# Projections moved behind the raw scores, and two small operations of a normalisation moved to GpSimd

## The chip, the cores and the metric

The kernel runs on one core of one Trainium2 chip. Its engines work side by side, each through its own queue in order, and wait for each other by semaphores: TensorE (PE in the profile; its weight loads are PEld), VectorE (DVE), ScalarE (ACT), GpSimd (POOL) and SyncE (SP), which issues most DMAs. TensorE and the vector engines meet in PSUM, which has 8 banks. The metric is the time of one execution on the device, in microseconds, lower is better; the number compared is the median of several runs.

## The reference

Sixteen batches of 256 tokens with 128 features go through one block of cross-attention and one mixture of experts:

```python
x = x + xattn(layernorm(x), ctx, ctx, Wq, Wk, Wv, Wo)   # 16 heads of 8, 64 context rows a batch
x = x + ffn(layernorm(x), ...)                          # 2 shared experts, 8 routed ones, the best 2 a token
...
scores = einsum('bhqd,bhkd->bhqk', q, k) / sqrt(8)
attn = softmax(scores, axis=1)                          # over the heads, not over the context
```

What matters for the change is the first line: the softmax runs over the 16 heads, so for each query and context row it needs a maximum and a sum over 16 values that lie in the free dimension. The second normalisation follows the attention; its inverse deviation is made with Newton steps.

## The kernel before

The kernel has three parts: a start (loads, keys, values, the first normalisation), the attention, and the experts. The change lies in the attention, which takes 27 to 154 us of the profiled execution.

The sixteen batches are taken in eight pairs, and each pair in two halves of its queries: sixteen units, u = 0 to 15, written out in four groups of four (`four_units(n)`, u = 4n + k). Unit u works on pair u // 2. One function `four_units` stands in the queue of each engine, and the order of the calls in it is that engine's order. For a unit:

- PE makes the raw scores of all heads in four PSUM banks (`raw_scores`, L1294). DVE takes the maximum over the heads (`max_heads`, L875). PE subtracts it in place, with a matmul by a negative identity (`minus_max`, L1303; it waits for `max_ready`). ACT takes exponentials in two halves (`exps`, L631). The next unit's raw scores use the same four banks and wait for these exponentials.
- A unit later DVE sums over the heads (`sum_heads`, L880) and takes the reciprocal (L883), and POOL multiplies (`normalise`, L425).
- Two units later PE multiplies with the values (`weighted_values`, L1313) and ACT copies the result (`copy_o`). Three units later PE projects it (`project_out`, L1325), and DVE adds it to X (`add_attention`, L887).

Laid between these, in units 0 to 6, is the rest of the prologue, one pair of batches in each unit: `prologue_rest(u)` projects the queries of pair u + 1 (`project_q`, L1260) and transposes the normalised rows of pair u + 2 (`transposes`, L1251). From pair 2 on all projections go to one bank, 7, and all transpositions to bank 6. ACT takes the high half of a projected q (`high_q`, L573), DVE the low half (`low_q`, L817), and both go through memory to be spread over the partitions. A projection may overwrite the bank once the low half of the pair before it is taken:

```python
def project_q(pair):
    pe.wait_ge(xnT_ready, pair + 1)
    if pair > 1:
        pe.wait_ge(qlo_ready, pair)
```

DVE's order in a unit, which the change leaves as it is but for two operations of `deviation_seed`, is:

```python
max_heads(u, k)
...
if k == 3 and not first:
    deviation_seed(n - 1, not second)
...
sum_heads(u - 1, (k - 1) % 4)
if second or first and k > 1:
    low_q(u)
...
add_attention(u - 3, (k + 1) % 2, 2 * n + (k - 3) // 2)
```

The second normalisation of two pairs goes on beside this in each group from the second on: DVE's `pair_stats` (L851, L856) in units with k = 1 and 2, the seed of an inverse square root in the unit with k = 3 (`deviation_seed`, L865 to L870), three Newton steps of four operations each on POOL (`inverse_deviation`, L438), the normalised rows on ACT (L643, L647), their low half on POOL (`ffn_inputs`, L449), and from the third group on the transposition of both halves on PE (`ffn_transposes`, L1372) with the copy on ACT (`copy_x2`, L661), in units with k = 1 and 2. `keep_going` issues matmuls whose result nobody reads.

Of the kernel before, what the change touches and what calls it, by code (L numbers as in the profile page):

```python
# [28 lines left out]
ALU = mybir.AluOpType  # L29
# [4 lines left out]
P = 128  # L34
# [4 lines left out]
PAIRS = B // 2  # L39
TILES = B * S // P  # L40
TP = TILES // PAIRS
# [6 lines left out]
W_SCALE = 64.0  # L48
# [8 lines left out]
NGRP = P // GRP  # L57
# [4 lines left out]
WEIGHT_UNITS = ((), ((3, 0),), ((3, 1),), ((3, 2),), ((3, 3),), ((3, 4), (3, 5)), ((4, 0), (4, 1)), ((4, 2), (4, 3)))  # L62
LN2_STEPS = 5
QUARTER = 4
BASICS, BUILT = 6, 22
SKIP = 1 << 20
NBANK = 8
BANK = 512
# [2 lines left out]
def xattn_moe_kernel(nc, x, ctx_t, wq_t, wk_t, wv_t, wo_t, cent_t, rbias, wfc_t, wproj_t, out, gathered, results):  # L71
    with ExitStack() as stack:
        def sb(name, shape, dt=F32):
            return stack.enter_context(nc.sbuf_tensor(name, shape, dt))

        def sem(name):
            return stack.enter_context(nc.semaphore(name))
# [28 lines left out]
        rstd2p1 = sb("rstd2p1", [P, 2 * TP])  # L106
        half_var, neg_mean = sb("half_var", [P, 2 * TP]), sb("neg_mean", [P, 2 * TP])
        shift2 = sb("shift2", [P, 2 * TP])
        consts = sb("consts", [P, 3, 2 * TP])
        xs = sb("xs", [P, TILES, ROW], F16)  # L110
        Mx = sb("Mx", [P, 2, P], BF16)
        Z = sb("Z", [P, 2, P])
# [117 lines left out]

        xn2_ready, x2_added, t2_ready, hi_ready, lo_ready, x2_ready = (
            sem(n) for n in ("xn2_ready", "x2_added", "t2_ready", "hi_ready", "lo_ready", "x2_ready"))
        ln2_step, seed_ready, newton_step, rstd2_ready = (
            sem(n) for n in ("ln2_step", "seed_ready", "newton_step", "rstd2_ready"))

# [121 lines left out]
        def _(pool):  # L357
# [3 lines left out]
            def then(ins):  # L361

                built[0] += 1
                ins.then_inc(masks, 1)
                pool.wait_ge(masks, built[0])
# [12 lines left out]
                then(g.memset(consts[:, i], value))  # L378
            for j in range(2):
                then(g.memset(vPad[j][:], 0.0))  # L380
            then(g.memset(consts[:, 2], W_SCALE))
            then(g.iota(iota8[:], [[-1, EXPERTS]], base=EXPERTS, channel_multiplier=0,
                        allow_small_or_imprecise_dtypes=True))
            then(g.memset(ident16[:], 0.0))
# [43 lines left out]
            def inverse_deviation(n):  # L428

                pool.wait_ge(seed_ready, n + 1)  # L430
                y, z = rstd2[:], newton[:]
                ops = [(z, y, y, ALU.mult), (z, z, half_var[:], ALU.mult), (z, z, consts[:, 0], ALU.add),
                       (y, y, z, ALU.mult)] * 3
                ops += [(rstd2p1[:], y, consts[:, 1], ALU.add), (shift2[:], y, neg_mean[:], ALU.mult)]
                for i, (o, a, b, op) in enumerate(ops):
                    if i == len(ops) - 2 and n:
                        pool.wait_ge(x2_added, 2 * n)
                    ins = g.tensor_tensor(o, a, b, op)  # L438
                    if i < len(ops) - 1:
                        ins.then_inc(newton_step, 1)  # L440
                        pool.wait_ge(newton_step, n * (len(ops) - 1) + i + 1)
                    else:
                        ins.then_inc(rstd2_ready, 1)
# [74 lines left out]
        def _(act):  # L518
# [140 lines left out]
            def copy_x2(pair):  # L659
                act.wait_ge(t2_ready, pair + 1)  # L660
                s.activation(x2[:, :, bass.ds(pair * BANK, BANK)], t2_ps, ACT.Copy).then_inc(x2_ready, 1)  # L661

            def four_units(n, first=False, second=False, third=False, last=False):
                for k in range(4):
                    u = 4 * n + k
                    if first and k == 3:
                        act.wait_ge(low_ready[0], 4)
                    exps(u, k, not first)
                    if not (first and k < 2):
                        if not first:  # L670
                            act.wait_ge(y_ready, u - 3)
                        copy_o(u - 2, k)
                    if first or second:
                        prologue_rest(u)
                    if k == 0 and not (first or second):
                        second_norm(n - 2, 1, not third)
                    if k == 1 and not first:
                        spread_v(1, 2 * n + 1)
                    if k in (1, 2) and not (first or second):
                        add_norm(n - 2, k - 1)  # L680
                        if third and k == 1:
                            act.wait_ge(low_ready[4], 4)
                        copy_x2(2 * n - 5 + k)
                    if k == 3 and not last:
                        spread_v(0, 2 * n + 2)
                if second:
                    act.wait_ge(low_ready[3], 6)
                if not first:
                    second_norm(n - 1, 0, not second)
# [80 lines left out]
        def _(dve):  # L770
# [88 lines left out]
            def deviation_seed(n, again):  # L859

                if again:
                    dve.wait_ge(xn2_ready, 2 * n)
                    dve.sem_inc(own_waits, 1)
                dve.wait_ge(ln2_step, LN2_STEPS * n + 4)
                v.tensor_scalar(var2[:], mv2[:, :, 1], EPS, None, ALU.add).then_inc(ln2_step, 1)  # L865
                dve.wait_ge(ln2_step, LN2_STEPS * n + 5)

                v.tensor_scalar(half_var[:], var2[:], -0.5, None, ALU.mult)
                v.tensor_scalar(neg_mean[:], mv2[:, :, 0], -1.0, None, ALU.mult)
                v.tensor_scalar(rstd2[:].bitcast(I32), var2[:].bitcast(I32), -0.5, float(0x5f3759df),  # L870
                                ALU.mult, ALU.add).then_inc(seed_ready, 1)

# [336 lines left out]
        def _(pe):  # L1209
# [123 lines left out]
            def four_units(n, first=False, inputs=False):  # L1333
                for k in range(4):
                    u = 4 * n + k
                    if k % 2 == 0:
                        pe.wait_ge(q_loaded[2 * n + k // 2], 64)
                    raw_scores(u, k, 2 * n + k // 2, first and k == 0)
                    if first and k < 3:
                        keep_going(6)  # L1340
                    if first and k == 3:
                        pe.wait_ge(wo_loaded, 16 * 4 * NGRP)
                    if not (first and k < 3):
                        project_out(u - 3, (k - 3) % 4, first and k == 3)
                    values = not (first and k < 2)
                    if values:
                        if k % 2 == 0:
                            pe.wait_ge(vPad_ready, 2 * n + k // 2)
                        if first and k == 3:
                            pe.wait_ge(oT_ready, 1)  # L1350
                    minus_max(u, k)
                    if values:
                        for half in range(2):
                            weighted_values(u - 2, (k - 2) % 4, half)
                    if u < 2 * 4:
                        prologue_rest(u)
                    if n == 2 and k == 1:
                        pe.wait_ge(qlo_ready, PAIRS)
                    if k in (1, 2) and inputs:
                        ffn_transposes(2 * n - 5 + k, n > 2 or k > 1)  # L1360

            def ffn_transposes(pair, again):
                if pair < LATE:
# [224 lines left out]
```

## Time and profile before

| | |
|---|---|
| median of 3 runs | 427.99 us (426.9 to 429.43) |
| the profiled execution | 429.59 us |
| its span in the trace | 427.8 us |
| mean granted TensorE clock | 0.913 |
| busy: PE, PEld, DVE, ACT, POOL | 75%, 58%, 73%, 66%, 63% |
| DMA | 36.17 MB, 85 GB/s over the span |
| chain that ended last | PE 37%, DVE 23%, issue 16%, POOL 13%, DMA 5%, ACT 3% |

The span is what the trace covers; the execution's own time has some 1.8 us around it. The chain that ended last is followed back from the last instruction, at each step to what released it. A granted clock of 1.00 is 2.4 GHz, 0.50 is 1.2 GHz.

### The profile page before, as it was taken

What the parts mean: (1) busy time and instruction counts of PE and PEld (TensorE: products, weight loads), DVE (VectorE), ACT (ScalarE), POOL (GpSimd) and SP (SyncE); (2) the same over time, 40 slices, a digit from 0 to 9 for tenths busy, and PEclk for the clock granted to TensorE, in tenths of its full rate; (3) what the DMA queues carried; (4) which work ended last, traced back from release to release, by engine and by line L of the source; (5) the groups of instructions that cost most, each with busy time, mean ns of one, the idle gap of its engine ahead of it and who ended that gap; (6) DMA issues with size and microseconds to landing.
All of it is one profiled execution on the core that took longest, in us unless ns stands there. A gap on an engine that the chain in (4) does not pass through costs nothing.

```text
span 427.8 us, 12009 instructions
## 1 busy us (share of the span) xinstructions
PE 322.3 (75%) x4112; PEld 249.5 (58%) x4113; DVE 312.5 (73%) x628; ACT 282.2 (66%) x530; POOL 269.3 (63%) x274
## 2 busy tenths in 40 slices
PE   5776866666666476879985999789999999999400
PEld 1564444434444363656653766669898998999300
DVE  4889577897999958984869664646666676776257
ACT  3878686778587645458865588547676676767165
POOL 6436647789787890377677772507777777777700
PEclk9999699979999957889999799969999999999955
DMA  8962223230000000011111430131332323231087
GB/s 273 298 228 120 74 75 100 87 90 25 2 2 2 2 2 0 20 49 54 40 49 52 135 71 14 39 100 51 94 91 67 101 71 80 77 96 54 10 321 268
DMA packets 28892, 36.17 MB, mean 85 GB/s; under 512 B 4900, under 2 KB 23975, under 8 KB 28336
## 3 DMA queue, kind: packets, MB, share of 16 engines
q1 hardware_dynamic: 24304, 27.13, 20.9%
q0 software_dynamic: 4544, 8.44, 6.2%
q8 instruction: 29, 0.48, 0.5%
q14 instruction: 15, 0.12, 0.1%
HBM read 21.74 MB, written 14.72 MB: 85 GB/s over the span
## 4 chain that ended last, share of the span: by engine, by line
PE 37%; DVE 23%; issue 16%; POOL 13%; DMA 5%; ACT 3%; SPq 1%; POOLq 1%; DVEq 0%; ACTq 0%
DVE Z L880 5%; POOL results L505 5%; POOL E L425 4%; PE banks L1501 3%; PE banks L1516 3%; PE banks L1502 3%; PE banks L1515 3%; PE banks L1503 3%; DVE E L954 3%; PE banks L1433 3%; PE banks L1517 3%; PE banks L1435 2%; PE banks L1437 2%; DVE Mx L875 2%; PE banks L1417 2%
## 5 line engine op out<-in xcount | busy, mean ns | idle before, releaser
L505 POOL DMA_INDIRECT results<-E,qRep x78 | 86.2, 1105 | 44.1 <-issue 27.0
L495 POOL DMA_INDIRECT gathered<-xs,slot x64 | 65.9, 1030 | 46.5 <-issue 18.6
L425 POOL TENSOR_TENSOR E<-E,rZ 128x1024 f32<-128x1024 f32 x32 | 68.3, 2156 | 22.8 <-DVE rZ L883 22.8
L1171 DVE TENSOR_TENSOR E<-hid,E 128x512 f16<-128x512 f32 x78 | 54.1, 693 | 37.8 <-ACT E L747 37.5
L745 ACT ACTIVATE hid<-banks 128x512 f32<-128x512 f32 x78 | 46.8, 600 | 43.7 <-PE banks L1503 25.3
L954 DVE TENSOR_TENSOR E<-hid,E 128x512 f16<-128x512 f32 x64 | 46.2, 735 | 19.1 <-ACT E L708 18.5
L1433 PE MATMUL banks<-wprojL,E 128*128 128x128 f16 x256 | 48.8, 227 | 14.3 <-DVE E L954 14.3
L707 ACT ACTIVATE hid<-banks 128x512 f32<-128x512 f32 x64 | 38.7, 605 | 31.3 <-PE banks L1419 30.1
L1515 PE MATMUL banks<-wprojL,E 128*128 x312 | 56.2, 219 | 1.7 <-issue 0.9
L1517 PE MATMUL banks<-wprojH,E 128*128 x312 | 55.7, 219 | 0.0
L1516 PE MATMUL banks<-wprojH,E 128*128 x312 | 55.6, 219 | 0.0
L1435 PE MATMUL banks<-wprojH,E 128*128 128x128 f16 x256 | 48.6, 226 | 0.0
L1437 PE MATMUL banks<-wprojH,E 128*128 128x128 f16 x256 | 48.6, 226 | 0.0
L747 ACT ACTIVATE E<-banks 128x512 f16<-128x512 f32 x78 | 47.1, 603 | 0.0
L875 DVE TENSOR_REDUCE Mx<-banks 128x128 bf16<-128x2048 f32 x16 | 36.5, 2282 | 14.1 <-PE banks L1294 14.0
L631 ACT ACTIVATE E<-banks 128x1024 f32<-128x1024 f32 x32 | 33.2, 1098 | 19.1 <-PE banks L1303 19.1
L1501 PE MATMUL banks<-qRep,wfcH 128*128 128x256 f16 x156 | 43.5, 279 | 0.5 <-issue 0.3
L1503 PE MATMUL banks<-qRep,wfcH 128*128 128x256 f16 x156 | 43.4, 278 | 0.0
L1502 PE MATMUL banks<-qRep,wfcL 128*128 128x256 f16 x156 | 43.4, 278 | 0.0
L1433 PEld LDWEIGHTS banks<-wprojL,E 128*128 128x128 f16 x256 | 25.9, 101 | 27.4 <-DVE E L954 22.2
L708 ACT ACTIVATE E<-banks 128x512 f16<-128x512 f32 x64 | 38.5, 602 | 0.0
L880 DVE TENSOR_REDUCE Z<-E 128x128 f32<-128x2048 f32 x16 | 36.4, 2276 | 0.0
(206 smaller groups left out, 831.2 us busy)
## 6 DMA issues: line engine op xcount, KB each, us to landing
qRep<-gathered SPq DMA_DIRECT2D x39, 129.0 KB, 2.3
qRep<-q_rows SPq DMA_DIRECT2D x32, 128.0 KB, 2.5
qRep<-results SPq DMA_DIRECT2D x8, 512.0 KB, 7.2
X<-in_x SPq DMA_DIRECT2D x4, 512.0 KB, 6.0
q_rows<-qRep SPq DMA_DIRECT2D x8, 256.0 KB, 2.1
out<-X SPq DMA_DIRECT2D x8, 256.0 KB, 4.1
xs<-in_wproj_t SPq DMA_DIRECT2D x1, 1536.0 KB, 6.6
results<-E,qRep POOLq DMA_INDIRECT x78
```

Of the source, the lines that this page charges most:

```text
L425: g.tensor_tensor(heads, heads, rZ[:, k % 2, :].unsqueeze(1).unsqueeze(3).broadcast_to([P, HH // 2, P, 2]), ALU.mult).then_inc(attn_ready, 1)
L495: g.indirect_dma_start(out=gathered, out_offset=bass.IndirectOffsetOnAxis(ap=slot[:, k, i:i + 1], axis=0), in_=xs[:, i, :], in_offset=None ...
L505: g.indirect_dma_start(out=results, out_offset=bass.IndirectOffsetOnAxis(ap=xg[:, k, h, 2 * D:ROW].bitcast(I32), axis=0), in_=yg[:, k, h, ...
L880: v.tensor_reduce(Z[:, k % 2, :], E[:, k].rearrange("p g q o -> p q g o"), AX_XY, ALU.add).then_inc(z_ready, 1)
L954: v.tensor_tensor(hidL[:, i % 2, c], hid[:, c], hidH[:, i % 2, c], ALU.subtract).then_inc(hlo_ready, 1)
L1433: t.matmul(o, hidH[:, e, c, tok], wprojL[:, e, f], start=(e == 0 and c == 0 and q == 0), stop=False, skip_group_check=True)
L1435: t.matmul(o, hidH[:, e, c, tok], wprojH[:, e, f], start=False, stop=False, skip_group_check=True)
L1437: last_product = t.matmul(o, hidL[:, e, c, tok], wprojH[:, e, f], start=False, stop=(e == 1 and c == FC - 1), skip_group_check=True)
L1501: t.matmul(o, wfcH[:, e, f], xgT[:, j, 1], start=True, stop=False)
L1515: t.matmul(o, gH[:, j, c, tok], wprojL[:, e, f], start=(c == 0), stop=False)
L1516: t.matmul(o, gH[:, j, c, tok], wprojH[:, e, f], start=False, stop=False)
L1517: last = t.matmul(o, gL[:, j, c, tok], wprojH[:, e, f], start=False, stop=(c == FC - 1))
```

## The change

`prologue_rest(u)` moves on PE from the end of a unit to just behind its raw scores. In units 3 to 7 the output projection moves from ahead of `minus_max` to behind it. Fourteen of the eighteen matmuls of `keep_going` in units 0 to 2 go. The transpositions for the experts move from the end of the units with k = 1 and 2 to behind the raw scores of the units with k = 2 and 3, and ACT's copies of them move to the same units. The half variance (times -0.5) and the negative mean of the second normalisation are no longer made by DVE ahead of the seed, but by POOL behind it, with two more constants; POOL waits for both before the first Newton step, and DVE's next `deviation_seed` waits for them as well. DVE's order and the semaphores that the projections wait for are as before.

```diff
--- before.py
+++ after.py
@@ -62,7 +62,7 @@
 WEIGHT_UNITS = ((), ((3, 0),), ((3, 1),), ((3, 2),), ((3, 3),), ((3, 4), (3, 5)), ((4, 0), (4, 1)), ((4, 2), (4, 3)))
 LN2_STEPS = 5
 QUARTER = 4
-BASICS, BUILT = 6, 22
+BASICS, BUILT = 6, 24
 SKIP = 1 << 20
 NBANK = 8
 BANK = 512
@@ -106,7 +106,7 @@
         rstd2p1 = sb("rstd2p1", [P, 2 * TP])
         half_var, neg_mean = sb("half_var", [P, 2 * TP]), sb("neg_mean", [P, 2 * TP])
         shift2 = sb("shift2", [P, 2 * TP])
-        consts = sb("consts", [P, 3, 2 * TP])
+        consts = sb("consts", [P, 5, 2 * TP])
         xs = sb("xs", [P, TILES, ROW], F16)
         Mx = sb("Mx", [P, 2, P], BF16)
         Z = sb("Z", [P, 2, P])
@@ -230,6 +230,7 @@
 
         xn2_ready, x2_added, t2_ready, hi_ready, lo_ready, x2_ready = (
             sem(n) for n in ("xn2_ready", "x2_added", "t2_ready", "hi_ready", "lo_ready", "x2_ready"))
+        halves_ready = sem("halves_ready")
         ln2_step, seed_ready, newton_step, rstd2_ready = (
             sem(n) for n in ("ln2_step", "seed_ready", "newton_step", "rstd2_ready"))
 
@@ -378,7 +379,8 @@
                 then(g.memset(consts[:, i], value))
             for j in range(2):
                 then(g.memset(vPad[j][:], 0.0))
-            then(g.memset(consts[:, 2], W_SCALE))
+            for i, value in enumerate((W_SCALE, -0.5, -1.0)):
+                then(g.memset(consts[:, 2 + i], value))
             then(g.iota(iota8[:], [[-1, EXPERTS]], base=EXPERTS, channel_multiplier=0,
                         allow_small_or_imprecise_dtypes=True))
             then(g.memset(ident16[:], 0.0))
@@ -428,6 +430,9 @@
             def inverse_deviation(n):
 
                 pool.wait_ge(seed_ready, n + 1)
+                g.tensor_tensor(half_var[:], var2[:], consts[:, 3], ALU.mult).then_inc(halves_ready, 1)
+                g.tensor_tensor(neg_mean[:], mv2[:, :, 0], consts[:, 4], ALU.mult).then_inc(halves_ready, 1)
+                pool.wait_ge(halves_ready, 2 * n + 2)
                 y, z = rstd2[:], newton[:]
                 ops = [(z, y, y, ALU.mult), (z, z, half_var[:], ALU.mult), (z, z, consts[:, 0], ALU.add),
                        (y, y, z, ALU.mult)] * 3
@@ -678,9 +683,10 @@
                         spread_v(1, 2 * n + 1)
                     if k in (1, 2) and not (first or second):
                         add_norm(n - 2, k - 1)
-                        if third and k == 1:
-                            act.wait_ge(low_ready[4], 4)
-                        copy_x2(2 * n - 5 + k)
+                    if third and k == 2:
+                        act.wait_ge(low_ready[4], 4)
+                    if k > 1 and not (first or second):
+                        copy_x2(2 * n - 6 + k)
                     if k == 3 and not last:
                         spread_v(0, 2 * n + 2)
                 if second:
@@ -860,13 +866,11 @@
 
                 if again:
                     dve.wait_ge(xn2_ready, 2 * n)
+                    dve.wait_ge(halves_ready, 2 * n)
                     dve.sem_inc(own_waits, 1)
                 dve.wait_ge(ln2_step, LN2_STEPS * n + 4)
                 v.tensor_scalar(var2[:], mv2[:, :, 1], EPS, None, ALU.add).then_inc(ln2_step, 1)
                 dve.wait_ge(ln2_step, LN2_STEPS * n + 5)
-
-                v.tensor_scalar(half_var[:], var2[:], -0.5, None, ALU.mult)
-                v.tensor_scalar(neg_mean[:], mv2[:, :, 0], -1.0, None, ALU.mult)
                 v.tensor_scalar(rstd2[:].bitcast(I32), var2[:].bitcast(I32), -0.5, float(0x5f3759df),
                                 ALU.mult, ALU.add).then_inc(seed_ready, 1)
 
@@ -1336,12 +1340,16 @@
                     if k % 2 == 0:
                         pe.wait_ge(q_loaded[2 * n + k // 2], 64)
                     raw_scores(u, k, 2 * n + k // 2, first and k == 0)
-                    if first and k < 3:
-                        keep_going(6)
-                    if first and k == 3:
-                        pe.wait_ge(wo_loaded, 16 * 4 * NGRP)
-                    if not (first and k < 3):
-                        project_out(u - 3, (k - 3) % 4, first and k == 3)
+                    if u < PAIRS:
+                        prologue_rest(u)
+                    if first and k == 0:
+                        keep_going(4)
+                    if n == 2 and k == 2:
+                        pe.wait_ge(qlo_ready, PAIRS)
+                    if k > 1 and inputs:
+                        ffn_transposes(2 * n - 6 + k, n > 2 or k > 2)
+                    if u >= PAIRS:
+                        project_out(u - 3, (k - 3) % 4, False)
                     values = not (first and k < 2)
                     if values:
                         if k % 2 == 0:
@@ -1349,15 +1357,13 @@
                         if first and k == 3:
                             pe.wait_ge(oT_ready, 1)
                     minus_max(u, k)
+                    if first and k == 3:
+                        pe.wait_ge(wo_loaded, 16 * 4 * NGRP)
+                    if 3 <= u < PAIRS:
+                        project_out(u - 3, (k - 3) % 4, u == 3)
                     if values:
                         for half in range(2):
                             weighted_values(u - 2, (k - 2) % 4, half)
-                    if u < 2 * 4:
-                        prologue_rest(u)
-                    if n == 2 and k == 1:
-                        pe.wait_ge(qlo_ready, PAIRS)
-                    if k in (1, 2) and inputs:
-                        ffn_transposes(2 * n - 5 + k, n > 2 or k > 1)
 
             def ffn_transposes(pair, again):
                 if pair < LATE:
```

## Rows read from the trace of the kernel before

**Rows 1.** The page, part 1: busy us (share) and instructions of each engine.

```profile
PE 322.3 (75%) x4112; PEld 249.5 (58%) x4113; DVE 312.5 (73%) x628; ACT 282.2 (66%) x530; POOL 269.3 (63%) x274
```

**Rows 2.** Stretches from maximum to maximum (units 3, 6, 7, 9): length, busy, clock, DMA.

```profile
50.10:58.61 8.51, 5.43 (x89) 3.62 (x90) 6.31 (x6) 5.66 (x11) 3.55 (x3) 1.00 0.23 73
...
75.62:83.54 7.92, 4.85 (x85) 3.21 (x86) 7.55 (x13) 5.47 (x11) 4.74 (x4) 1.00 0.33 101
83.54:91.76 8.22, 3.91 (x76) 2.53 (x76) 8.15 (x10) 7.05 (x13) 6.95 (x18) 0.94 0.24 66
...
98.53:107.03 8.50, 4.46 (x85) 3.05 (x86) 6.86 (x12) 7.04 (x15) 8.50 (x6) 1.00 0.01 3
```

**Rows 3.** Timeline, unit 4: start, us, engine, line, operation [idle before <-releaser].

```profile
58.46 1.16 PE L1325 MATMUL banks<-wo,oT 128*128 128x128 f32 x8
...
58.61 2.29 DVE L875 TENSOR_REDUCE Mx<-banks 128x128 bf16<-128x2048 f32 x1 [2.17 <-PE banks L1294]
...
61.05 1.02 PE L1303 MATMUL banks<-Mx,negI 128*128 128x512 bf16 x4 [1.43 <-DVE Mx L875]
61.73 2.06 ACT L631 ACTIVATE E<-banks 128x1024 f32<-128x1024 f32 x2
...
62.00 1.12 PE L1313 MATMUL banks<-E,vPad 128*32 128x128 f32 x32
...
64.00 0.63 DVE L817 TENSOR_TENSOR qRep<-banks,qRep 128x512 f16<-128x512 f32 x1
...
64.77 1.08 PE L1260 MATMUL banks<-x,xs 128*64 128x256 f32 x8 [1.65 <-DVE qRep L817]
...
65.79 0.66 PE L1251 MATMUL banks<-ident,xn 128*128 128x128 f32 x4
...
66.37 0.67 PE L1294 MATMUL banks<-qRep,kRep 32*64 32x128 f16 x32
...
67.12 2.29 DVE L875 TENSOR_REDUCE Mx<-banks 128x128 bf16<-128x2048 f32 x1 [2.17 <-PE banks L1294]
```

**Rows 4.** Line 817 (low half of q): who waited for it, us, times.

```profile
  PE banks L1260: 7.2, 5
```

**Rows 5.** Waits of 50 to 84 us: us in total, times, longest.

```profile
DVE Mx L875 <- PE banks L1294: 9.5, 4, 4.3
```

**Rows 6.** Timeline of PE alone, around its two low stretches.

```profile
45.98 1.98 PE L1260 MATMUL banks<-x,xs 128*64 128x256 f32 x8 [0.57 <-DVE qRep L817]
47.89 1.12 PE L1251 MATMUL banks<-ident,xn 128*128 128x128 f32 x4
48.93 1.07 PE L1294 MATMUL banks<-qRep,kRep 32*64 32x128 f16 x32
...
91.99 2.05 PE L1325 MATMUL banks<-wo,oT 128*128 128x128 f32 x8 [2.84 <-DVE X L887]
94.19 1.86 PE L1303 MATMUL banks<-Mx,negI 128*128 128x512 bf16 x4 [0.16 <-DVE Mx L875]
95.99 1.87 PE L1313 MATMUL banks<-E,vPad 128*32 128x128 f32 x32
97.78 0.67 PE L1294 MATMUL banks<-qRep,kRep 32*64 32x128 f16 x32
```

**Rows 7.** One stretch: length, busy time of each engine, granted clock, DMA.

```profile
43.50:49.80 6.30, 5.73 (x76) 3.42 (x72) 2.30 (x3) 3.22 (x6) 5.21 (x4) 0.50 0.21 62
```

**Rows 8.** Timeline, second normalisation in unit 11, DVE and GpSimd.

```profile
117.01 0.16 DVE L870 TENSOR_SCALAR rstd<-var 128x8 int32<-128x8 int32 x1
...
117.26 0.20 POOL L438 TENSOR_TENSOR newton<-rstd 128x8 f32<-128x8 f32 x1 [0.46 <-DVE rstd L870]
...
117.53 0.20 POOL L438 TENSOR_TENSOR newton<-newton,half_var 128x8 f32<-128x8 f32 x1
```

**Rows 9.** Timeline, end of unit 9 on PE, start of unit 10 on DVE.

```profile
105.75 0.61 PE L1372 MATMUL banks<-ident,xs 128*128 128x128 f16 x8 [2.75 <-POOL xs L449]
...
107.03 2.29 DVE L875 TENSOR_REDUCE Mx<-banks 128x128 bf16<-128x2048 f32 x1 [1.46 <-PE banks L1294]
```

## The prediction

> **What bounds the kernel now.** I read the page first: no engine is busy for more than 75% of the span [rows 1], so shares don't tell what an edit is worth; the stages do. The change touches the sixteen attention units, so I next cut the span at the starts of their maxima. Unit 3 takes 8.51 us at full clock, of which VectorE (DVE) works 6.31; units 4 and 5 repeat it; unit 6 is the last with a projection [rows 2]. Third view: the order of one such unit (unit 4), in time. From the start T of its maximum (58.61): the maximum, 3.1 us of sum (for the unit before) and reciprocal, then the low half of a pair's q at T+5.39. Only then can TensorE (PE) run the next projection, at T+6.16; behind it come four transpositions and the next raw scores, and DVE sits idle 2.17 us until the next maximum [rows 3]. The fourth view asks who waits for that low half: the projection, five times, 7.2 us in all [rows 4], once each in units 2 to 6. What bounds a prologue unit is thus a loop of DVE's four operations and 2.2 us of PE work behind the fourth.
>
> **The move of projection and transpositions.** The diff takes `prologue_rest(u)` on PE from the end of unit u to just behind `raw_scores(u)`, ahead of `minus_max(u)`. It doesn't touch DVE's order, nor the wait in `project_q`. For pair u+1 that wait is for `low_q(u)`, because both pairs use bank 7; and `low_q(u)` stands on DVE behind the maximum of unit u and the sum of unit u-1. So in units 2 to 6 the projection can't run while the maximum is taken. PE reaches it at T and stands until T+6.16 [rows 3, 4]. (In unit 1 the wait is met from the prologue, in unit 0 there is no projection.) Queued behind it on PE are the transpositions, `minus_max(u)`, the output projection, the weighted values and the next raw scores. ScalarE's exponentials wait for `minus_max`, the next raw scores for the exponentials, the next maximum for the raw scores. Work that lay beside DVE's sum becomes a chain.
>
> Its price at full clock, from rows 3: to the projection 6.16; projection to transpositions 1.02; to the next step 0.58; `minus_max` to weighted values 0.95; output projection 1.16 (it ran in the maximum's shadow before, and the diff puts it behind `minus_max`); weighted values 1.12; raw scores to maximum 0.75. Sum 11.74, against 8.51: +3.23. The exponentials add nothing: they end 2.74 us after `minus_max` starts (61.05 to 61.73, and 2.06), while PE's own 0.95, 1.16 and 1.12 last 3.23. At half clock the same steps are 1.91, 1.04, 1.80, 2.05, 1.79 and, for the raw scores, 1.07 and some 0.1 of handover [rows 6]: 9.76 in place of 5.58, a unit of 15.92, +7.41.
>
> **Which clock.** PE now rests 1.43 and 1.65 us in a prologue unit [rows 3] and is granted 1.00 [rows 2]. After the change it rests 6.2 us in one piece. Rows on rests of under 3 us are divided: after 2.84 us the output projection took 2.05 us, not 1.16 [rows 6], after 2.75 us eight transpositions ran at full speed, 0.61 us [rows 9]. A rest twice as long I take to bring the low level (1.2 GHz) every time. How long it stays: one low stretch held 0.50 for at least 6.3 us [rows 7], the other lasted from the first matmul at 91.99 until the raw scores took 0.67 again at 97.78, 5.8 us of nearly steady work [rows 6]. Counted from the work, 5.8 us of each burst are slow: 3.32 of its 5.58 us get done in them, 2.26 remain, the unit takes 6.16+8.06=14.22. Counted as 6.3 us from a fall 2.8 us into the rest, only 2.9 us of the burst are slow: 1.66 done, 3.92 left, 12.98. I take the middle, 4.4 us slow: 13.6, +5.1 a unit.
>
> By the Trainium skill (TensorE: Matmul & The Clock Gate, What's actually happening) the throttled state is the default and activity releases it. That speaks against this change: by it every burst begins slow, and a sum wholly at full clock drops out. The two rows on short rests agree with it only in one case of two.
>
> **Unit by unit.** Units 3 to 5: 3 x 5.1 = 15.3. Unit 6 has no transpositions (0.58 to 1.04, say 0.8) and took 7.92 [rows 2]: 13.6-0.8-7.92 = +4.9. Unit 2: its projection started at 45.98 already, at half clock, and 1.91, 1.04 and 1.17 later, at 50.10, the next maximum [rows 2, 6], 4.12 in all. Now `minus_max` and the weighted values (1.80, 1.79) come between: +3.59 if all is slow; with 4.4 us slow, 2.5 of the 4.42 us that it takes at full clock are done, 1.9 remain, 6.3 in all, +2.2. At full clock 4.42-4.12 = +0.3. Unit 7 has neither step, and its 8.22 us are full of DVE's work, 8.15 [rows 2]: nothing. The dropped filler matmuls (14 of 18) cost what the clock costs, which is in these sums. Sum: 15.3+4.9+2.2 = +22.4; all at full clock 3 x 3.23+3.24+0.3 = +13.2; all at half 3 x 7.41+6.96+3.59 = +32.8.
>
> **The second normalisation's transpositions.** In unit 9 PE stood 2.75 us for GpSimd's rows and so made unit 10's maximum 1.46 us late [rows 9]. They move behind the raw scores of units 10 and 11 (14 and 15), where the maximum covers their 0.61 us. Unit 9 has DVE busy for 6.86 of 8.50 us [rows 2], so there is room for the gain of 1.46; it is nothing if another wait takes the place. ScalarE's copies move along, and unit 11's transpositions wait for unit 10's copy, which now lies behind that unit's exponentials and an addition: `minus_max` can come 0 to 0.6 late there, beside DVE's sum of the unit before, which covers it. The other three places show no gap like it; I count no more.
>
> **Half variance and negative mean on GpSimd.** DVE loses two operations like the seed's 0.16 us in each of three passes; the seed comes up to 0.33 earlier, I take 0.15. GpSimd gains two of 0.20 us and a handover (0.27 from start to start against 0.20) ahead of the first Newton step, which began 0.25 after the seed [rows 8]: 0.48. Net +0.33 where Newton's end decides (normalisation of the attention weights is queued behind it), -0.15 where DVE does. I take +0.1 for each pass, ends -0.3 and +0.5: +0.3. The Trainium skill (GPSIMD Engine Reference, 8. Key points) has DVE about twice as fast elementwise; by that two times 0.32, or +0.24 more a pass. The rows, 0.20 against 0.16, don't bear that out at this size. Two more constants at the start cost 0 to 0.6 by the same 0.20 rows; 0 taken, as unit 0 waits for q rows from memory.
>
> Sum: 22.4-1.46+0.3 = +21.2. The profiled execution took 429.59 (span 427.8), 1.6 over the median 427.99 of three runs (426.9 to 429.43). So 450.8 against its own time, 449 against the median. A 0.5% step, 2 us, is about what a measurement can tell from no change.
>
> **Rivals.**
> A. The clock doesn't fall: the rest is longer but the bursts are dense too. +13.2-1.2 = +12, 440. For it the 2.75 us rest without a fall; against it 2.84 with one.
> B. The clock never recovers within a burst: +32.8-1.2 = +31.6, 460. For it: [rows 7], where weighted values and projections didn't bring it back in 6.3 us; bursts here are only about 10 us, every one after a rest.
> C, the other side: the projection does run under the maximum, as its `low_q` is done by the time PE gets there. Then DVE's idle time ahead of the maxima of units 3 to 6 goes, 9.5 us [rows 5]: 427.99-9.5-1.2 = 417. It decides if PE's wait on the low half is over before the maximum ends. Against it: five waits on exactly that operation, already at the later place [rows 4], and DVE's unchanged order.
> D. PE passes the waiting projection and does `minus_max` first: nothing but the -1.2 is left, 427. Against it: in the unit of rows 3 nothing went ahead of the waiting projection. By the Trainium skill (TensorE: Matmul & The Clock Gate, Part 1) only weight loads are pulled ahead, matmuls keep their order; the trace agrees.
>
> **The numbers.** Mine (a fall in each rest, recovery 2.9 to 5.8 us into the burst) 0.60: its own range is 446 (1.5+3 x 4.47+4.3-1.2 = +18) to 452 (2.8+3 x 5.71+5.5-1.2 = +24.2). A 0.13, B 0.20, C 0.03, D 0.02; 0.02 for slower in a way that I don't see. The range from A to B, 440 to 460, leaves out the far halves of both, C and D: about 2 in 10. Faster 0.03, same 0.02, slower 0.95.
>
> **What the profile after would show.** Right: the projection's waits for the low half of q grow from 7.2 us to some 30 us in five places; `minus_max` of units 2 to 6 starts behind the transpositions, 5 us or more after its maximum's end; the maxima of units 3 to 6 lie 12 to 15 us apart with 5 us or more of DVE idle; the granted clock falls in these stretches; from unit 7 on, lengths within 1.5 us of before, unit 9 shorter. Wrong: a projection that ends while the maximum runs (C); `minus_max` ahead of it (D); distances of 11.7 at 1.00 (A) or about 16 at 0.50 (B). The least sure step is the clock's return, worth 4 us a unit.

## The result, and the profile after

The change makes the kernel slower: 449.73 us (median of 10 runs, 448.27 to 450.89) against 428.12 us (10 runs beside them, 426.6 to 430.13), a ratio of 1.0495 with a 95% interval of 1.0468 to 1.0522. The forecast was 449, with 440 to 460 as its range. The span of the profiled execution grew from 427.8 to 449.2 us, by 21.4.

I read the profile after as I had read the one before: stretches from maximum to maximum first. These answer to [rows 2] (units 3, 6, 7 and 9; columns as there):

```profile
53.49:67.63 14.14, 7.89 (x88) 5.38 (x88) 6.41 (x6) 5.97 (x12) 5.32 (x3) 0.64 0.19 57
95.32:108.64 13.32, 6.99 (x84) 4.53 (x84) 7.57 (x14) 6.06 (x12) 6.44 (x4) 0.74 0.19 60
108.64:115.15 6.51, 3.58 (x76) 2.71 (x76) 6.44 (x9) 5.58 (x10) 2.87 (x15) 1.00 0.01 3
121.93:128.90 6.97, 3.99 (x76) 2.45 (x76) 6.79 (x13) 5.73 (x13) 6.97 (x6) 1.00 0.01 2
```

Unit 3 takes 14.14 us in place of 8.51, with the granted clock at 0.64 in place of 1.00; VectorE's work in it is nearly the same, 6.41 us against 6.31. Unit 6 is 5.40 longer. Units 7 and 9 are shorter than before, by 1.71 and 1.53.

Units 0 to 14, each worked out as the distance of two maxima's starts (line 875 before, 879 after), in us:

| unit | 0 | 1 | 2 | 3 | 4 | 5 | 6 | 7 | 8 | 9 | 10 | 11 | 12 | 13 | 14 |
|---|---|---|---|---|---|---|---|---|---|---|---|---|---|---|---|
| before | 5.65 | 7.07 | 10.21 | 8.51 | 8.51 | 8.50 | 7.92 | 8.22 | 6.77 | 8.50 | 7.24 | 6.28 | 6.11 | 6.99 | 7.23 |
| after | 5.62 | 7.06 | 12.70 | 14.14 | 13.90 | 13.79 | 13.32 | 6.51 | 6.78 | 6.97 | 7.20 | 7.76 | 5.95 | 6.97 | 7.20 |

The first maximum starts 0.94 us later than before, and from the last one to the end of the span it is 1.70 us less. So units 2 to 6 cost 24.20 us; units 7 and 9 give 3.24 back, and unit 11 costs 1.48. With the smaller differences that is 21.4.

The order inside one of the long units (unit 4), which answers to [rows 3]:

```profile
67.63 2.29 DVE L879 TENSOR_REDUCE Mx<-banks 128x128 bf16<-128x2048 f32 x1 [1.27 <-PE banks L1298]
...
73.02 0.63 DVE L823 TENSOR_TENSOR qRep<-banks,qRep 128x512 f16<-128x512 f32 x1
...
73.79 1.97 PE L1264 MATMUL banks<-x,xs 128*64 128x256 f32 x8 [6.24 <-DVE qRep L823]
...
75.69 1.12 PE L1255 MATMUL banks<-ident,xn 128*128 128x128 f32 x4
...
76.60 1.91 PE L1307 MATMUL banks<-Mx,negI 128*128 128x512 bf16 x4
...
77.76 2.05 ACT L636 ACTIVATE E<-banks 128x1024 f32<-128x1024 f32 x2 [6.31 <-PE banks L1307]
...
78.31 1.50 PE L1329 MATMUL banks<-wo,oT 128*128 128x128 f32 x8
...
79.74 1.12 PE L1317 MATMUL banks<-E,vPad 128*32 128x128 f32 x32
...
80.79 0.67 PE L1298 MATMUL banks<-qRep,kRep 32*64 32x128 f16 x32
...
81.53 2.29 DVE L879 TENSOR_REDUCE Mx<-banks 128x128 bf16<-128x2048 f32 x1 [1.26 <-PE banks L1298]
```

The low half of q (line 823) stands where it stood, 5.39 us behind the maximum's start. The projection (1264) waits for it, 6.16 us behind that start, after a rest of 6.24 us. But now the subtraction of the maximum (1307) is queued behind the projection and the transpositions, 8.97 us after the maximum's start in place of 2.44; the exponentials and the next raw scores (1298) follow, and the next maximum. VectorE's four operations and TensorE's six lie end to end. Who waited for line 823 answers to [rows 4]:

```profile
  PE banks L1264: 32.6, 5
```

32.6 us in place of 7.2, again five times. The clock in the same unit: its rest, its burst up to the weighted values, and what is left of it (columns as in [rows 2]; the granted clock stands behind the five busy times):

```profile
67.63:73.79 6.16, 0.00 (x0) 0.03 (x1) 5.98 (x4) 3.81 (x10) 0.61 (x1) 0.89 0.00 0
73.79:79.74 5.95, 5.95 (x24) 3.77 (x25) 0.00 (x0) 1.98 (x2) 4.70 (x3) 0.54 0.40 132
79.74:81.53 1.79, 1.72 (x65) 1.35 (x64) 0.42 (x1) 0.61 (x3) 0.00 (x0) 1.00 0.04 9
```

The clock falls within the rest (0.89 over it) and stays at the low level, 1.2 GHz, for most of the burst: 0.54 over 5.95 us, which is 0.50 for some 5.5 of them.

### The profile page after: what moved, and what is told of

The parts are those of the page before. It is cut to its first block, busy times and chain, and to the rows that moved or that the text cites. A ratio compares the mean times of both kernels' runs of the same rounds, so it can differ in the third digit from the quotient of the medians.

```text
span 449.2 us, 11955 instructions
## 1 busy us (share of the span) xinstructions
PE 327.6 (73%) x4084; PEld 252.7 (56%) x4085; DVE 310.7 (69%) x622; ACT 280.8 (63%) x530; POOL 270.9 (60%) x282
## 4 chain that ended last, share of the span: by engine, by line
PE 51%; DVE 21%; issue 9%; ACT 7%; POOL 7%; DMA 3%; SPq 1%; POOLq 0%; DVEq 0%; ACTq 0%
PE banks L1522 4%; PE banks L1521 4%; DVE Z L884 4%; PE banks L1523 4%; PE banks L1507 4%; PE banks L1508 4%; PE banks L1509 4%; POOL E L427 3%; PE banks L1264 3%; PE banks L1439 2%; PE banks L1329 2%; PE banks L1307 2%; DVE E L958 2%; PE banks L1441 2%; PE banks L1443 2%
## 5 line engine op out<-in xcount | busy, mean ns | idle before, releaser
L1439 PE MATMUL banks<-wprojL,E 128*128 128x128 f16 x256 | 47.9, 224 | 13.8 <-DVE E L958 13.8
L1441 PE MATMUL banks<-wprojH,E 128*128 128x128 f16 x256 | 47.8, 224 | 0.0
L1443 PE MATMUL banks<-wprojH,E 128*128 128x128 f16 x256 | 47.8, 224 | 0.0
L1264 PE MATMUL banks<-x,xs 128*64 128x256 f32 x64 | 12.9, 547 | 33.4 <-DVE qRep L823 32.6
```

What stands on the lines that cost most here:

```text
L1439: t.matmul(o, hidH[:, e, c, tok], wprojL[:, e, f], start=(e == 0 and c == 0 and q == 0), stop=False, skip_group_check=True)
L1441: t.matmul(o, hidH[:, e, c, tok], wprojH[:, e, f], start=False, stop=False, skip_group_check=True)
L1443: last_product = t.matmul(o, hidL[:, e, c, tok], wprojH[:, e, f], start=False, stop=(e == 1 and c == FC - 1), skip_group_check=True)
```

## The experiments

Three theories were to be told apart. **L:** the cost comes from the wait for the low half of q, with the clock as a second term. **O:** it comes from the output projection, which the diff puts behind the subtraction. **K:** the clock is the whole cost. Ratios are to the kernel before.

### Fillers in the rest

```diff
@@ def prologue_rest(u):     (the changed kernel)
+    if 1 < u < PAIRS - 1:
+        if u > 3:
+            pe.wait_ge(x_added, u - 3)
+        for _ in range(40):            # then 24
+            t.matmul(y_ps[:, 3 * P:4 * P], ident[:], ident[:], start=True, stop=True)
     if 0 < u < PAIRS - 1:
         project_q(u + 1)
```

> The changed kernel, with 40 matmuls whose result nobody reads (5.3 us at full clock) ahead of each projection of units 2 to 6, so that TensorE works while it would rest. Theory L with the clock as a second term: the wait stays, the granted clock stays at 1.00; units 3 to 6 go from 13.3 to 14.1 us to 11.2 to 11.8, unit 2 from 12.7 to 10.5, 438 to 441 us in all. Rival K (the clock is the whole cost): units of about 8.5 us again, 428 to 430 us. Rival (the clock costs nothing): 449 to 451 us, or more.

452.14 us, 1.0525 (1.0464 to 1.0585). I had mis-sized the filler: forty took 9.2 us and held the projection up by 3 us a unit, so that the total says nothing. But the burst behind them (unit 4), at a clock of 1.00, took only 5.17 us. So once more with 24:

> The changed kernel, with 24 matmuls whose result nobody reads ahead of each projection of units 2 to 6. Forty of them took 9.2 us, 3 us longer than the rest that they were to fill (each is two matmuls in the trace, 0.23 us together); 24 take 5.5 us and end before the low half of q is there. With the forty, the burst from projection to maximum took 5.1 us, all of it at a granted clock of 1.00. Theory L with the clock as a second term: units 3 to 6 take 6.16 + 5.1 = 11.3 us, unit 2 10.5 to 11, 438 to 440 us in all. Rival K (the clock is the whole cost): units of 8.5 us, 428 to 430 us. Rival (the clock costs nothing): 449 to 451 us.

439.65 us, 1.0283 (1.0245 to 1.0321). Its unit 4, and under it a stretch of 12 us, longer than a unit, for the clock:

```profile
62.39 5.62 PE L1287 MATMUL banks<-ident 128*128 128x128 f32 x48
62.54 2.29 DVE L879 TENSOR_REDUCE Mx<-banks 128x128 bf16<-128x2048 f32 x1 [1.28 <-PE banks L1303]
...
68.70 1.08 PE L1264 MATMUL banks<-x,xs 128*64 128x256 f32 x8 [0.68 <-DVE qRep L823]
...
70.21 1.03 PE L1312 MATMUL banks<-Mx,negI 128*128 128x512 bf16 x4
...
73.11 0.67 PE L1303 MATMUL banks<-qRep,kRep 32*64 32x128 f16 x32
...
73.86 2.29 DVE L879 TENSOR_REDUCE Mx<-banks 128x128 bf16<-128x2048 f32 x1 [1.27 <-PE banks L1303]
```

```profile
61.00:73.00 12.00, 11.32 (x168) 9.77 (x157) 6.67 (x6) 7.19 (x14) 6.03 (x4) 1.00 0.25 81
```

The fillers (line 1287) end at 68.01, the projection starts at the same 6.16 us, and the burst lasts 5.16 us. The units are 10.86 (unit 2), 11.33, 11.32, 11.32 and 10.92 us: 12.1 more than before and 12.1 less than after the change. So in these units the cost splits in half: the order of the work is 12.1 us, the clock that follows from the rest the other 12.1. By the medians of whole executions, each against the kernel before, it is 11.7 us with the fillers and 21.6 without, which leaves 10 for the clock; so the halves are good to a microsecond or two. K falls, and so does the rival that the clock costs nothing.

### TensorE's prologue alone

```diff
@@ PE, four_units     (the kernel before)
                         project_out(u - 3, (k - 3) % 4, first and k == 3)
+                    if u < PAIRS:
+                        prologue_rest(u)
...
                     minus_max(u, k)
...
-                    if u < 2 * 4:
-                        prologue_rest(u)
```

> The kernel before with one edit on TensorE: the rest of the prologue moves ahead of the subtraction of the maximum, behind the output projection, which stays in the maximum's shadow; the filler matmuls stay, nothing else moves. Theory L (the projection waits for the low half of q, which stands on VectorE behind the maximum and a sum): units 2 to 6 lengthen nearly as in the change, about 1 us a unit less because the output projection is off the chain: 12.5 to 13 us each in units 3 to 6, 445 to 450 us in all. Rival O (it is the output projection behind the subtraction that costs): it is back in the shadow, so 428 to 432 us.

445.69 us, 1.0424 (1.0348 to 1.05), in the range of L. Its unit 4:

```profile
65.80 2.29 DVE L875 TENSOR_REDUCE Mx<-banks 128x128 bf16<-128x2048 f32 x1 [6.42 <-PE banks L1294]
...
71.96 1.98 PE L1260 MATMUL banks<-x,xs 128*64 128x256 f32 x8 [5.15 <-DVE qRep L817]
...
74.78 1.91 PE L1303 MATMUL banks<-Mx,negI 128*128 128x512 bf16 x4
...
78.19 0.67 PE L1294 MATMUL banks<-qRep,kRep 32*64 32x128 f16 x32
...
78.94 2.29 DVE L875 TENSOR_REDUCE Mx<-banks 128x128 bf16<-128x2048 f32 x1 [6.80 <-PE banks L1294]
```

The projection again starts 6.16 us behind the maximum. Units 3 to 6 take 12.76, 13.14, 12.35 and 11.91 us, two of them below the 12.5 to 13 that were expected and one above, 50.2 in all; with the output projection on the chain, in the changed kernel, they took 55.2. So its place costs 5.0 us in four units by these two traces, its effect on the clock included, and the rest of the price is there without it. (The run with the copy first, below, has the changed kernel's order in these units and takes 53.8, so 5.0 is uncertain by more than 1 us.) O falls as the cause and stays as a term. This kernel keeps the eighteen filler matmuls of `keep_going`, and its units 0 to 2 take 5.61, 7.08 and 12.62 us, against 5.62, 7.06 and 12.70 after the change: that the change drops most of them shows no cost.

### The low half of q ahead of the sum, in both kernels

```diff
@@ DVE, four_units
                     max_heads(u, k)
+                    if second or first and k > 1:
+                        low_q(u)
...
                         sum_heads(u - 1, (k - 1) % 4)
-                    if second or first and k > 1:
-                        low_q(u)
```

In the changed kernel:

> The changed kernel, with VectorE's low half of q moved from behind the sum to right behind the maximum; TensorE's order is that of the change. Theory L: the projection is reached about 3 us after the maximum's start and not 6.2; units 3 to 6 take 8.2 to 9.5 us, 427 to 432 us in all. Rival O (the output projection behind the subtraction, or the order on TensorE as such, costs): units stay above 11 us, 440 us or more.

430.12 us, 1.0038 (1.0016 to 1.006). Unit 4 of it:

```profile
59.35 2.29 DVE L879 TENSOR_REDUCE Mx<-banks 128x128 bf16<-128x2048 f32 x1 [1.28 <-PE banks L1298]
...
62.38 1.08 PE L1264 MATMUL banks<-x,xs 128*64 128x256 f32 x8 [3.11 <-DVE qRep L823]
...
64.16 1.91 PE L1307 MATMUL banks<-Mx,negI 128*128 128x512 bf16 x4
...
69.20 2.29 DVE L879 TENSOR_REDUCE Mx<-banks 128x128 bf16<-128x2048 f32 x1 [1.27 <-PE banks L1298]
```

The wait ends 3.03 us behind the maximum's start, 3.13 earlier, and nearly the whole loss is gone; units 2 to 6 take 46.6 us, against 43.7 before and 67.9 after the change. Units 3 and 4, at 9.82 and 9.85 us, are longer than the 9.5 that was expected at most; units 5 and 6 take 8.21 and 9.43. In unit 4 the subtraction still runs at half clock (1.91), 1.78 us after a rest of 3.11 us has ended.

In the kernel before:

> The kernel before, with VectorE's low half of q moved from behind the sum to right behind the maximum; TensorE's order is that of before. Theory L: the projection no longer waits, the 2.17 us of idle time ahead of the maxima go; units 3 and 4 take 6.4 to 7.2 us (VectorE's own 6.3 us of work), units 5 and 6 7.6 to 7.9 with their statistics, 419 to 424 us in all. Rival (another engine, GpSimd or ScalarE, bounds these units right behind it): units of 8 us or more, 426 to 429 us.

422.48 us, 0.9847 (0.9795 to 0.99). The same kernel was measured a second time, with this expectation:

> The kernel before with VectorE's low half of q right behind the maximum, once more, beside the two others on one chip. Theory: 421.5 to 423.5 us as before; units 3 and 4 of 6.8 us.

The second time it took 423.09 us, 0.9898 (0.9858 to 0.9938), with units 3 and 4 of 6.78 and 6.79 us. One unit of the first run:

```profile
50.84 0.68 DVE L817 TENSOR_TENSOR qRep<-banks,qRep 128x512 f16<-128x512 f32 x1
...
53.08 1.08 PE L1260 MATMUL banks<-x,xs 128*64 128x256 f32 x8
...
54.67 0.67 PE L1294 MATMUL banks<-qRep,kRep 32*64 32x128 f16 x32
...
55.42 2.29 DVE L875 TENSOR_REDUCE Mx<-banks 128x128 bf16<-128x2048 f32 x1 [0.44 <-PE banks L1294]
```

The projection no longer waits for the low half: it starts right behind the weighted values, and 0.44 us of idle time are left ahead of the maximum, where there were 2.17 [rows 3]. Units 3 and 4 take 6.79 and 6.78 us. The runs in the two kernels together show the mechanism from both sides: one VectorE operation's place is worth 4 to 7 us without the change and some 20 with it.

### The other two parts alone

The halves on GpSimd as in the diff, and nothing else:

> The kernel before, with the half variance and the negative mean made by GpSimd as in the change, nothing else. Theory: Newton's end 0.33 us later where it decides, VectorE up to 0.3 us earlier where that decides, net within 1 us of before: 427.5 to 430 us. Rival H: the shorter unit 7 of the changed kernel (6.5 us against 8.2) comes from this edit, since two of VectorE's operations there took 0.78 and 1.09 us and one of them is gone: 426 to 427.5 us, with a unit 7 of 6.5 to 7.2 us.

427.34 us, 0.9993 (0.9967 to 1.002): no difference that can be told. The median lies just below the range of the theory and within that of H, so it is the trace that decides between them. The handover costs nearly what was worked out (the changed kernel; answers to [rows 8]):

```profile
111.01 0.17 DVE L874 TENSOR_SCALAR rstd<-var 128x8 int32<-128x8 int32 x1
...
111.26 0.20 POOL L433 TENSOR_TENSOR half_var<-var,consts 128x8 f32<-128x8 f32 x1 [3.95 <-DVE rstd L874]
111.42 0.20 POOL L434 TENSOR_TENSOR neg_mean<-mv,consts 128x8 f32<-128x8 f32 x1
...
111.71 0.20 POOL L443 TENSOR_TENSOR newton<-rstd 128x8 f32<-128x8 f32 x1
```

The first Newton step starts 0.70 us behind the seed in place of 0.25. But rival H, that the shorter unit 7 comes from here, falls: this kernel's unit 7 takes 8.07 us, and VectorE's operations there are still slow, the seed (line 873) now in place of the half variance. Above them stand two multiplications of GpSimd (line 412):

```profile
83.54 2.28 POOL L412 TENSOR_TENSOR wprojL<-xs,wprojH 128x512 f16<-128x512 f32 x2
...
83.94 0.78 DVE L871 TENSOR_SCALAR var<-mv 128x8 f32<-128x8 f32 x1
84.76 1.09 DVE L873 TENSOR_SCALAR rstd<-var 128x8 int32<-128x8 int32 x1
```

Each of the two slow operations begins while one of the multiplications runs and ends as that one ends: at 84.72 and 85.85, the multiplications at 84.70 and 85.82.

In the kernel with TensorE's prologue alone moved, where VectorE still makes both halves, GpSimd has no operation running there. The same place is quick, and unit 7 takes 6.69 us:

```profile
105.41 0.16 DVE L865 TENSOR_SCALAR var<-mv 128x8 f32<-128x8 f32 x1
105.61 0.17 DVE L868 TENSOR_SCALAR half_var<-var 128x8 f32<-128x8 f32 x1
```

The transpositions for the experts, with their copies, and nothing else:

> The kernel before, with the transpositions for the experts and their copies moved as in the change, nothing else. Theory: unit 9 gains 1.5 us, unit 11 loses 0 to 1.5 us because its transpositions wait for a copy that now stands behind an addition: 427 to 429 us. Rival: the moved transpositions cost nothing in unit 11 of this faster kernel and the gain stays: 426 to 427 us.

425.03 us, 0.9938 (0.9911 to 0.9965), better than either expectation. Unit 9 takes 7.22 us (8.50 before), unit 11 6.53 (6.28). That is 1.0 of the 3.8 us by which its span is shorter (424.0). Another 3.4 us lie behind the last maximum. That stretch takes 283.2 to 287.3 us in the thirteen traces, 286.9 in the kernel before, and 283.2 and 284.3 in the two kernels that move only TensorE's prologue or only the halves: that this edit shortens it isn't shown.

In the changed kernel the transpositions of unit 11 (line 1378) wait for the copy (666) of the pair before, and then run at half clock, with the output projection (1329) behind them, so that the subtraction (1307) starts 2.04 us after the maximum's end:

```profile
136.10 2.26 DVE L879 TENSOR_REDUCE Mx<-banks 128x128 bf16<-128x2048 f32 x1
136.64 1.00 ACT L666 ACTIVATE x<-banks 128x1024 f16<-128x1024 f32 x1
...
137.79 1.01 PE L1378 MATMUL banks<-ident,xs 128*128 128x128 f16 x8 [2.50 <-ACT x L666]
...
138.59 2.02 PE L1329 MATMUL banks<-wo,oT 128*128 128x128 f32 x8
...
140.40 1.17 PE L1307 MATMUL banks<-Mx,negI 128*128 128x512 bf16 x4
```

The kernel with 24 fillers separates the two. Its transpositions of unit 11 come as late (1.84 us behind the maximum's start, here 1.69) after nearly the same wait (2.34 us, here 2.50), but the granted clock over the unit is 1.00 and not 0.78: it takes 6.62 us. So of the 1.48 us that unit 11 loses, 0.34 come without a low clock and the other 1.14 with it.

With the copy ahead of ScalarE's addition:

```diff
@@ ACT, four_units     (the changed kernel)
+                    if third and k == 2:
+                        act.wait_ge(low_ready[4], 4)
+                    if k > 1 and not (first or second):
+                        copy_x2(2 * n - 6 + k)
                     if k in (1, 2) and not (first or second):
                         add_norm(n - 2, k - 1)
-                    if third and k == 2:
-                        act.wait_ge(low_ready[4], 4)
-                    if k > 1 and not (first or second):
-                        copy_x2(2 * n - 6 + k)
```

> The changed kernel, with ScalarE's copy of the transposed rows ahead of its addition in units 10 and 14 (1.65 us earlier). Theory: unit 11's transpositions wait for that copy; they run some 1.6 us earlier, the subtraction of the maximum follows the maximum again, and unit 11 takes 6.1 to 6.6 us in place of 7.76; 448 to 449.5 us in all. Rival: unit 11 is long for its low clock; it stays at 7.3 us or more.

449.41 us, 1.0509 (1.0464 to 1.0553).

```profile
133.77 0.61 PE L1378 MATMUL banks<-ident,xs 128*128 128x128 f16 x8 [0.91 <-ACT x L666]
...
135.88 1.04 PE L1307 MATMUL banks<-Mx,negI 128*128 128x512 bf16 x4 [0.55 <-DVE Mx L879]
...
142.55 1.86 PE L1307 MATMUL banks<-Mx,negI 128*128 128x512 bf16 x4 [1.07 <-DVE Mx L879]
```

Unit 11 takes 6.57 us, as expected, at a granted clock of 1.00; so this run moves the copy and the clock together and doesn't decide between theory and rival. And the subtraction of unit 12 (the last row) now falls into a low stretch of the clock, 1.86 us for what takes 1.04 at the full level, and unit 12 takes 7.30 in place of 5.95: the two together 13.87 against 13.71. In this trace the gain was given back one unit later.

### A faster kernel

The kernel before with the low half early, the transpositions for the experts moved, the copy ahead of the addition, and the halves on GpSimd:

> The kernel before, with VectorE's low half of q right behind the maximum (TensorE's prologue stays at the end of the unit), the transpositions for the experts behind the raw scores as in the change, but with ScalarE's copy of them ahead of its addition, and the halves on GpSimd. Theory: 422.5 us with the first alone, less the 2.3 us by which its unit 9 is longer than VectorE's work: 419 to 421.5 us. Rival: GpSimd, busy without a gap in units 7 to 9, takes the gain back in the next units: 422 to 424 us.

421.61 us, 0.9869 (0.9828 to 0.9911), a little above the 419 to 421.5 that were expected. The same with the halves left on VectorE:

> The kernel before, with VectorE's low half of q right behind the maximum and the transpositions for the experts behind the raw scores, with ScalarE's copy of them ahead of its addition; the halves stay on VectorE. Theory: the two gains lie in different units and add up: 422.5 less the 2.3 us that unit 9 is longer than VectorE's work, 419 to 421 us, and 0 to 1 us under the same kernel with the halves on GpSimd, because the Newton steps begin sooner. Rival: the halves on GpSimd are what made the combined kernel's last part short; without them 421.5 to 423 us.

420.78 us, 0.9847 (0.9811 to 0.9883), the lowest median here. Unit 9, 9.32 us with the low half alone, is 6.97 and 7.22 in these two. The intervals of the three kernels overlap: that they beat both kernels of the study is shown, which of them is best is not.

## Why the prediction was right

**The main step** held as it was put: the wait in `project_q` ends with `low_q(u)`, at 6.16 us, wherever the projection stands in TensorE's queue, and what is queued behind it becomes a chain. Moving the low half alone undoes nearly all of the loss: 430.12 us against 449.73, a ratio of 1.0038 to the kernel before.

**Its price at full clock** was put at +13.2 us and measured 12.1, with fillers to hold the clock. The burst was 5.16 us long; the sum had 5.58, of whose six terms four came out 0.07 to 0.17 shorter.

**The clock** fell in every one of the rests. Of the two readings, 2.9 and 5.8 us of each burst at the low level, the second was the better: 5.5 us in unit 4. The middle that I took made units 3 to 5 13.6 us long; they are 14.14, 13.90 and 13.79. Units 2 to 6 together, put at +22.4, cost 24.2. That is two errors against each other: 13.2 at full clock was 1.1 too much, and the 9.2 that the sum leaves for the clock was 2.9 too little. Nor was the better reading right for its reason. It counted the slow time from the start of the work; in unit 4 the clock fell 4.8 us behind the maximum's start, 1.4 us ahead of the work, and was low for some 6.8 us. By the Trainium skill (TensorE: Matmul & The Clock Gate, What's actually happening) the low state is the default and activity releases it; the trace agrees in all five rests of 6 us and more.

**Unit 9** gained 1.53 us, 1.46 expected. In the changed kernel the transpositions start where the maximum already runs, and wait for GpSimd beside it (unit 10; answers to [rows 9]):

```profile
128.90 2.26 DVE L879 TENSOR_REDUCE Mx<-banks 128x128 bf16<-128x2048 f32 x1
...
129.62 0.61 PE L1378 MATMUL banks<-ident,xs 128*128 128x128 f16 x8 [2.06 <-POOL xs L454]
```

**Unit 11** is where a step failed: I had let `minus_max` come 0 to 0.6 us later there, beside DVE's sum, which was to cover it. It starts 4.30 us behind the maximum's start, where it was 2.32, so 1.98 us later: the transpositions wait 2.50 us for the copy, and the clock falls in that wait. The unit lost 1.48 us, most of it with the clock.

**The halves** were put at +0.3 us, and alone can't be told from 0 (-1.4 to +0.9 by the interval). Their price was a guess between two signs, and the runs don't sharpen it.

**Unit 7** is the other step that failed. I had put it at nothing because its 8.22 us were "full of DVE's work, 8.15"; it gained 1.71. Of the 8.15 us some 1.5 were no work: VectorE's two operations of 0.78 and 1.09 us, which take 0.16 and 0.17 in the changed kernel. The thirteen traces hold 114 operations of `deviation_seed` (lines 865 to 870 before). The 36 that take 0.32 us or more all began while GpSimd was in an elementwise operation, and ended 0.02 to 0.03 us behind the end of that operation; the other 78 take 0.16 to 0.17 us, and none of them began with more than 0.12 us of such an operation to go. In the kernel before, GpSimd multiplies weights (line 410) from 85.34 to 87.62 us, just when unit 7's seed is made; in the changed kernel, where unit 6 is 5.40 us longer, the same two multiplications end at 107.31, ahead of unit 7's maximum (108.64), and GpSimd has stood idle for 3.95 us when its half variance follows the seed at 111.26. Where units 3 and 4 take 8.51 us or less, unit 7 takes 8.1 to 8.5, whichever engine makes the halves. No run moved GpSimd's multiplications by themselves.

**Not foreseen** were also 0.94 us ahead of the first maximum and -1.70 us behind the last. The run with the copy first has the changed kernel's start, and its first maximum comes at 27.21 us, 0.04 later than before; the stretch behind the last maximum differs by 4.1 us among the thirteen traces (283.2 to 287.3). Neither can be put down to the change.

The two gains that I hadn't foreseen, 3.41 us, nearly cancel the late first maximum, unit 11 and what units 2 to 6 cost more, 4.2 us together. So that the forecast of 449 came this close to 449.73 is partly luck.

## What to carry to other kernels

Before moving work into a shadow, follow its last wait to the engine that ends it, and read where that operation stands in that engine's own queue: here the work was moved under a maximum, while the operation that releases it stood behind that maximum and a sum. A wait that moves forward in an in-order queue takes along all that is queued behind it. And count what the new rest does to TensorE's clock as a term of its own: here it doubled the price of the long units.

## What the runs showed of the hardware

The rest in each of units 3 to 6 is of the same length, but the clock did not fall at the same place in it: in unit 4 the granted clock over the rest was 0.89, so that it fell some 4.8 us into it and was low for some 6.8 us in all; unit 3's mean of 0.64 makes some 10.2 us at the low level, unit 6's 0.74 some 6.9. With the low half early in the changed kernel, unit 4's projection behind a rest of 3.11 us still ran at full speed (1.08 us), and the subtraction that followed it did not (1.91); in unit 5 of the same run, behind a rest of the same 3.11 us, the clock stayed at 1.00 and the unit took 8.21 us, against unit 4's 9.85.

A VectorE operation of 128x8 elements that takes 0.16 us by itself took up to 1.09 us where GpSimd was in an elementwise operation as it began: it ended when that one did, 36 times in 36. So part of a small operation's time in a trace can be a wait for another engine, and VectorE's busy time is then more than its work.
